# An attention and quantised feed-forward kernel on eight cores: the order of work around the softmax is changed

### Which function is being tuned?

```python
# x: (4, 512, 512), ctx: (4, 512, 256), all float32
query = ctx @ Wq.T + bq                      # 512 x 128 per batch
key = ctx @ Wk.T + bk
attention = softmax(query @ key.T, axis=-1)  # 512 x 512 per batch
x = x + layernorm(x) @ attention.T
def bitlinear(v, w):                         # 8-bit values in groups of 64, 1-bit weights
    s = max(abs(v), over each group of 64)
    q = round(v * 127 / s) * s / 127
    return q @ (sign(w) * mean(abs(w))).T
n = layernorm(x)
h = silu(bitlinear(n, w1)) * bitlinear(n, w2)    # 2048 wide
x = x + bitlinear(h, w3)
```

### Which lines change?

VectorE takes the statistics of both blocks of x ahead of the first maximum, and divides the softmax rows 0 and 1 itself as well as 2; GpSimd keeps row 3. The exponential of block 2 now comes behind ScalarE's first copy to `pt`, and its copy of block 3 ahead of the first sign. Half of the values' products on the second block are issued behind the third turning, and some filler products on zeros move. ScalarE sums the second half of weight chunk 0 and VectorE the first half of chunk 2, where each had the other's. Near the end ScalarE takes the sign of chunk 9 and the first hidden copy ahead of the work on chunk 10. The first and second gate products have a low part ahead of a high part, and one low store on VectorE comes ahead of a maximum.

```diff
--- before.py
+++ after.py
@@ -299,12 +299,10 @@
                 nc.gpsimd.tensor_tensor(bounds[:, t, :], var_eps[:, t, :], powers[:], ALU.pow)._wait_ge(
                     var_done, t + 1).then_inc(bounds_done, 1)
 
-            normalise(0)
-            normalise(1)
             take_x_rstd(0)
+            take_x_rstd(1)
+            shift_x(0)
             normalise(3)
-            shift_x(0)
-            take_x_rstd(1)
             shift_x(1)
             take_bounds(0)
             take_bounds(1)
@@ -340,7 +338,7 @@
                     mm = nc.tensor.transpose(PT_BANK[i][:, n * P:(n + 1) * P], probs[:, i, n * P:(n + 1) * P], ident[:])
                 mm.then_inc(probs_turned, 1)
 
-            def values(t, first, last):
+            def values(t, first, last, since=0, upto=NT):
 
                 if first == 0:
                     pe.wait_ge(xt_loaded, 16)
@@ -352,11 +350,11 @@
                     pe.wait_ge(exp_done, 2 * t + part + 1)
                 for i in range(first, last + 1):
                     pe.wait_ge(pt_ready[i], 1)
-                for n in range(NT):
+                for n in range(since, upto):
                     mm = nc.tensor.matmul(VALUE_BANK[t][part][:, lo - base:hi - base], xt[:, t, n, :],
                                           pt[:, n, lo:hi], start=(lo == base and n == 0),
                                           stop=(hi == end and n == NT - 1))
-                if hi == end:
+                if hi == end and upto == NT:
                     mm.then_inc(values_done[t], 1)
 
             def sum_scale(i):
@@ -475,23 +473,24 @@
             pe.wait_ge(ident_ready, 2)
             pe.wait_ge(consts_ready, 6)
             turn_probs(0)
-            keep_warm(1, bank[0])
             turn_probs(1)
             values(0, 0, 0)
+            values(0, 1, 1, upto=NT // 2)
             turn_probs(2)
-            values(0, 1, 1)
+            values(0, 1, 1, since=NT // 2)
             turn_probs(3)
             values(0, 2, 2)
             values(0, 3, 3)
             values(1, 0, 1)
             values(1, 2, 3)
             turn_input(0, 0)
+            keep_warm(1, bank[2])
             turn_input(0, 1)
-            keep_warm(2, bank[2])
+            keep_warm(1, bank[2])
             project(0, GATE, HI)
             project(1, GATE, HI)
+            project(0, GATE, LO)
             project(2, GATE, HI)
-            project(0, GATE, LO)
             project(1, GATE, LO)
             turn_input(1, 0)
             turn_input(1, 1)
@@ -619,17 +618,17 @@
             store_queries(1)
             take_exp(0)
             take_exp(1)
+            store_pt(0)
             take_exp(2)
-            store_pt(0)
             take_exp(3)
             nc.scalar.activation(spare_col[:, 1:2], warm[:, 0:1], ACT.Silu)
+            store_pt(3)
             take_sign(0, 0)
-            store_pt(3)
             take_sign(1, 0)
             sum_abs(0, 0)
             take_sign(0, 1)
-            sum_abs_first(2, 0)
-            take_sign(2, 0, after_sum=True)
+            sum_abs(0, 1)
+            take_sign(2, 0)
             start_sign(1, 1)
             store_input_hi(0, 0)
             store_input_hi(0, 1)
@@ -655,10 +654,10 @@
             take_sign(7, after_sum=True)
             take_sign(8)
             take_silu(6)
+            take_sign(9)
+            store_hidden_hi(0)
             sum_abs_first(10)
-            store_hidden_hi(0)
             take_sign(10, after_sum=True)
-            take_sign(9)
             store_hidden_hi(1)
             sum_abs_first(11)
             store_hidden_hi(2)
@@ -891,28 +890,30 @@
             nc.vector.memset(warm[:], 0.0).then_inc(warm_ready, 1)
 
             nc.vector.tensor_scalar(kt[:], K_BANK[:], wkb[:, CT * D:], None, ALU.add)._wait_ge(k_done, 1).then_inc(k_ready, 1)
+            take_x_stats(0)
+            take_x_stats(1)
             take_max(0)
+            take_x_mean(0)
+            take_x_mean(1)
+            take_x_var(0)
+            take_x_var(1)
             take_max(1)
             invert(0)
+            normalise(0)
             take_max(2)
             invert(1)
-            take_x_stats(0)
+            normalise(1)
             take_max(3)
-            take_x_mean(0)
+            take_x_shift(0)
+            store_pt(1)
             invert(2)
-            take_x_var(0)
             normalise(2)
-            store_pt(1)
+            take_x_shift(1)
             invert(3)
-            take_x_shift(0)
-            take_x_stats(1)
-            take_x_mean(1)
             store_pt(2)
-            take_x_var(1)
             add_values(0, 0)
             take_low(0, 0)
             take_stats(0, 0)
-            take_x_shift(1)
             add_values(0, 1)
             take_top(0, 0)
             take_top(0, 1)
@@ -941,8 +942,8 @@
             take_mean(1)
             centre()
             take_var(1)
+            store_input_lo(0, 1)
             find_centred_max()
-            store_input_lo(0, 1)
             invert_input_max(1)
             bound_inverse(1)
             set_input_step(1)
@@ -950,7 +951,7 @@
             round_centred(1)
             dequantise_input(1, 0)
             dequantise_input(1, 1)
-            sum_abs(0, 1)
+            sum_abs(2, 0)
             sum_abs(2, 1)
             sum_abs(3, 0)
             store_input_lo(1, 0)
```

### What did one profiled run look like?

How to read it: one execution, slowest core, us unless ns; L and a number is a source line. 1 busy time by engine, 2 the same in 40 slices (tenths; PEclk the granted TensorE clock), 3 DMA queues, 4 the chain that set the end, 5 groups by cost and what they waited for, 6 DMA issues and landing times.

```text
span 78.9 us, 1328 instructions; the slowest of 8 cores (77.4 to 78.9 us)
## 1 busy us (share of the span) xinstructions
PE 73.6 (93%) x370; PEld 53.7 (68%) x370; DVE 59.6 (75%) x143; ACT 55.2 (70%) x73; POOL 7.4 (9%) x21
## 2 busy tenths in 40 slices
PE   2999999999996999999999999999989999999960
PEld 2994776689984658456567636776854888888850
DVE  0000036899999999959999999749999999983860
ACT  0600053799999999999999997499999998204000
POOL 5000000649340040000000000000000000000000
PEclk9999999999999999999999999999999999999999
DMA  0998999999999998199999899700000000000043
GB/s 0 221 222 245 301 316 332 307 353 370 328 303 320 345 361 312 46 295 316 208 312 312 274 312 283 312 33 0 0 0 8 0 0 0 0 0 0 4 142 124
DMA packets 3174, 15.02 MB, mean 190 GB/s; under 512 B 352, under 2 KB 1120, under 8 KB 1632
## 3 DMA queue, kind: packets, MB, share of 16 engines
q1 hardware_dynamic: 2880, 14.42, 58.2%
q10 hardware_dynamic: 288, 0.52, 2.1%
HBM read 14.42 MB, written 0.52 MB: 189 GB/s over the span
## 4 chain that ended last, share of the span: by engine, by line
PE 40%; ACT 22%; DVE 19%; DMA 11%; issue 5%; DVEq 0%; SPq 0%
PE bank L444 14%; DMA raw<-w_t 11%; ACT sign L560 10%; PE bank L316 7%; ACT sign L582 4%; PE bank L414 4%; PE bank L334 3%; PE bank L320 3%; ACT raw L577 3%; PE bank L428 2%; ACT hid L602 2%; PE bank L325 2%; PE bank L401 2%; DVE xs L730 2%; DVE nmax L704 2%
## 5 line engine op out<-in xcount | busy, mean ns | idle before, releaser
L560 ACT ACTIVATE sign<-raw 128x2048 fp32r<-128x2048 f32 (+1 forms) x15 | 22.5, 1511 | 0.1
L401 PE MATMUL bank<-sign,in_lo 128*128 128x512 f32 x64 | 18.0, 419 | 0.0
L401 PE MATMUL bank<-sign,in_hi 128*128 128x512 bf16 x64 | 16.0, 388 | 0.0
L401 PEld LDWEIGHTS bank<-sign,in_lo 128*128 128x128 f32 x64 | 11.7, 188 | 3.0
L401 PEld LDWEIGHTS bank<-sign,in_hi 128*128 128x128 f16 x64 | 5.7, 98 | 7.6 <-issue 1.6
L678 DVE TENSOR_REDUCE abs_sums<-raw 128x1 f32<-128x1024 f32 (+1 forms) x6 | 10.2, 1747 | 0.0
L316 PEld LDWEIGHTS bank<-warm 128*128 128x128 f32 x40 | 7.5, 254 | 3.0 <-issue 2.9
L316 PE MATMUL bank<-warm 128*128 128x128 f32 x40 | 7.9, 344 | 1.5 <-DVE warm L891 1.5
L582 ACT ACTIVATE sign<-raw 128x2048 fp32r<-128x2048 f32 (+1 forms) x5 | 7.9, 1572 | 1.6 <-DMA raw<-w_t 1.6
L608 ACT CAST hid_hi<-bank 128x512 fp32r<-128x512 f32 x8 | 4.7, 581 | 4.8 <-PE bank L414 4.7
L444 PE MATMUL bank<-sign,hid_lo 128*128 128x512 f32 x28 | 7.9, 406 | 0.0
(11 more groups left out here) (84 smaller groups left out, 101.9 us busy)
## 6 DMA issues: line engine op xcount, KB each, us to landing
raw<-w_t SPq DMA_DIRECT2D x12, 1024.0 KB, 12.6
ctxt<-ctx_t ACTq DMA_DIRECT2D x2, 256.0 KB, 4.3
xt<-x_t SPq DMA_DIRECT2D x1, 512.0 KB, 7.0
xs<-x_rows SPq DMA_DIRECT2D x1, 512.0 KB, 8.7
out<-xs SPq DMA_DIRECT2D x4, 128.0 KB, 1.8
wkb<-wk_b SPq DMA_DIRECT2D x1, 128.5 KB, 2.7
wqb<-wq_b SPq DMA_DIRECT2D x1, 128.5 KB, 5.2
```

The costliest lines, as they stand in the source:

```text
L401: mm = nc.tensor.matmul(PROJ_BANK[(u, y)][:], (in_hi, in_lo)[part][:, t, k, :], upper_halves(signs) if part == HI else signs, start=(k == ...
L560: nc.scalar.activation(sign[j][:, cols_of(j, h)], raw[j % RING][:, cols_of(j, h)], ACT.Sign)._wait_ge(raw_loaded[j % RING], 16 * (j // RIN ...
```

### How fast was the old version?

| | before |
|---|---|
| median of 3 runs (lowest to highest) | 79.98 us (79.71 to 80.43) |
| time of the profiled execution | 80.44 us |
| span of the profiled execution, slowest core | 78.9 us (the cores: 77.4 to 78.9) |
| granted TensorE clock, mean | 0.998 to 1.000 on all cores |
| PE (TensorE matmul) busy | 73.6 us, 93% |
| DVE (VectorE) busy | 59.6 us, 75% |
| ACT (ScalarE) busy | 55.2 us, 70% |
| POOL (GpSimd) busy | 7.4 us, 9% |
| chain that ended last, share of the span | PE 40%, ACT 22%, DVE 19%, DMA 11%, issue 5% |

### What was expected?

VectorE was taken as the chain up to 26 us, then TensorE almost without pause to the end; +1.0 us at the high copy less 0.6 us returned gave +0.4 us, 80.4 us, range 79.3 to 81.2 us.

### What happened to the run time?

New time over old: 1.0096, so slower.

The changed kernel took 80.94 us (median of 4 runs, 80.73 to 81.19) against 79.86 us before (4 runs, 79.71 to 80.43). The measured ratio is 1.0096, with a 95% interval of 1.0049 to 1.0143; the two medians alone give 1.0135, which lies inside it. So the change costs 0.8 to 1.1 us. The profiled execution took 81.09 us with a span of 79.3 us; the eight cores' spans are 78.2 to 79.3 us (77.4 to 78.9 before), at a granted clock of 0.997 to 1.000.

A forecast was written before the change was run, and what follows sets the result against it.

The forecast's parts named there:

- The high copy about 1.0 us later: ScalarE's first copy of the rounded input expected at 26.9 us, 1.0 us later, delaying the projections by as much.
- x lands at 11.1 us and makes the first maximum 0.5 us late: VectorE's statistics wait for x and end at about 12.5 us; first maximum some 0.5 us later than 12.10 us.
- The third exponential late by the statistics, by two divisions between the maxima and by a copy ahead of it: ScalarE's softmax: divisions of about 0.48 us each and a 0.6 us copy move it from 14.99 to near 16.3 us.
- 0.6 us of it comes back, as ScalarE's wait for a chunk of weights and TensorE's small pauses take it up: Late in the kernel: ScalarE's 1.58 us wait absorbs its delay; TensorE's 0.36 us of pauses before 58.09 us close.
- The exchanged sums let one transfer begin earlier, and no more: Weight transfers: one begins earlier, but the following ones still hang on ScalarE's later sums; no size given.
- The strongest way to a faster kernel: ScalarE's copies not held up, projections start earlier, reordered end adds 0.5 us: 79.0 us; faster by over 1%: chance 0.23.

### Why the time fell within the range, and where the prediction was wrong

The forecast was 80.4 us, with 79.3 to 81.2 us as the range; 80.94 us was measured. The sum was 1.0 us of delay at the high copy of the input (ScalarE's first copy of the turned, rounded input, from which the projections start), less 0.6 us that comes back later: +0.4 us. Measured were +0.8 us by the ratio of 1.0096 and +1.1 us by the medians, about twice the forecast or more, and the time stayed within 1% of before only just.

The main cause of the slower time is the new order of ScalarE's work around the softmax: a copy of turned probabilities ahead of the third exponential, and the last copy ahead of the first sign of the weights. Each makes ScalarE wait for TensorE with independent work behind it. Put alone into the kernel before, this order made it 1.64% slower (1.22 to 2.06%), more than the whole change (0.96%).

With x loaded ahead of the turned x in the changed kernel, taking this order back out brought the ratio from 1.0113 to 1.0035 and the high copy from 16.62 to 16.16 us after the start of VectorE's copy of the keys (15.95 us in the kernel before). All times below that are called on the scale are counted from that start. With x still loaded late, taking the order out brought the ratio only from 1.0096 to 1.0074, and those intervals overlap. Either of the two places alone costs about as much as both: with x loaded first and one of them put back, the high copy stayed at 16.60 or 16.57 us, so undoing only one gains nothing there.

- **The high copy about 1.0 us later.** The size was right: 1.01 us in the median over the cores. That its parts add up to it is in part luck: the new order of ScalarE alone made it 1.34 us later in the kernel before, and the wait for x, which the forecast counted in full, was partly hidden. In the profiled core the ScalarE steps were forecast at 16.3 us (third exponential), 17.2 (fourth), 19.9 (last copy) and 26.9 (high copy); the trace has 16.50, 17.18, 20.23 and 27.25 us.
- **x lands at 11.1 us and makes the first maximum 0.5 us late.** The mechanism holds, the size varies by core: in the changed kernel's profile VectorE waited 0.48 to 1.28 us for x on all eight cores, and the first maximum came 0.25 to 1.06 us late. I had drawn the chain from this to the exponentials as if it were passed on in full. It is not: TensorE was still on the energies, so the first turning of probabilities starts at 5.23 us on the scale in the kernel before and at 5.22 to 5.24 us on seven of the changed kernel's eight cores. With the wait removed, the third exponential stayed at 6.35 us and ScalarE's change of tables behind the exponentials at 7.82 us. The wait delays the third and fourth turnings instead, and so the last copy (9.94 us with it in the median, 9.60 us without). With x's statistics moved alone, the kernel before took 0.37% more (-0.05 to 0.8%). What the wait for x costs on top of ScalarE's order is 0.34 us at the end in the medians of the traces and about 0.15 us in the mean core span; the ratio did not show it (1.0113 without the wait, 1.0096 with it, the intervals overlapping).
- **The third exponential late by the statistics, by two divisions between the maxima and by a copy ahead of it.** Wrong in part: with ScalarE's order alone in the kernel before, and neither statistics nor divisions moved, the third exponential already started at 6.35 us on the scale (5.08 us before) and the table load at 7.82 us, as in the whole change. The place behind the copy suffices. In the kernel before that order cost 1.27 us to the end, in the changed kernel with x loaded first only 0.31 us (66.58 against 66.27 us). The traces show where the two part: in the first case the fourth turning starts at 9.56 us in place of 8.90, since VectorE waited 0.79 us for the third exponential; in the second it starts at 8.93 us against 8.91. There VectorE copies block 1 before it needs that exponential, and the third turning starts at 8.01 us with either order. That this place of the copy is what hides the delay is argued from the rows; no run moved it alone.
- **0.6 us of it comes back, as ScalarE's wait for a chunk of weights and TensorE's small pauses take it up.** This is the term that was wrong. I read it from the slowest core, where the first hidden copy had waited for the transfer of chunk 10; that core does get 0.96 us back (its last addition ended at 66.88 us before and at 67.10 us after, though its high copy is 1.18 us later). But on four of the eight cores of before nothing of such a wait reached the end: two had none, and two waited 0.58 and 0.69 us and still ended at 65.98 us. From the high copy to the end it is 50.03 us there and 49.96 us in the changed kernel, so next to nothing returns, 0.07 us. Moving the sign of chunk 9 and the first hidden copy ahead of chunk 10, alone, made the kernel before 0.29% faster (0.04 to 0.54%), some 0.2 us. With 0.2 us in the sum in place of 0.6, it would have been 80.8 us.
- **The exchanged sums let one transfer begin earlier, and no more.** Right by the trace: the eighth chunk is issued at 25.95 us in place of 31.79 us, but the next not before 35.83 us, and the slices of DMA activity have their hole at 36 to 38 us in place of 32 to 34 us. The strongest way to a faster kernel that I named, 79.0 us, needed copies that do not hold ScalarE up; both held it up, in the profiled core by 0.59 and 0.76 us.

What is left, 0.16 us of mean core span and 0.21 us at the high copy with x loaded first and ScalarE's order back, was not taken apart by a run. It is the net cost of everything else in the change: the place of the statistics, the divisions on VectorE, TensorE's order, the exchanged sums, and the late part of ScalarE's order, which gives a little back. In the traces the third turning is later there (8.01 us on the scale, 7.57 us before), since VectorE copies block 1 before it divides row 2; that this is the cause is argued from the rows, not shown.

### What carries over to other kernels?

An engine that works in written order should not be given a wait for another engine while independent work stands behind it; put the independent operation first. Two such waits in a row need not add up (here 16.60, 16.57 and, with both, 16.62 us against 16.16 us), so undo them together before judging either. Count such a shift at the last point where all cores agree, and on all cores: the slowest core of one profile may have a wait of its own that makes the change look cheaper than it is. Work moved out of one engine's chain does not by itself pay: here, with x landed in time and ScalarE's order back, VectorE's rounded input was ready for turning at 15.15 us in place of 14.94, and moving the statistics alone did not make the kernel before faster (0.37% slower, -0.05 to 0.8%).

### What did the runs show of the hardware that was not expected?

Counted from the first operation behind the loads, the cores of an undisturbed execution agree within 0.02 us over 66.6 us, up to the last addition (66.57 to 66.59 us on eight cores with x loaded first), so a move of 0.1 us can be read from one profile although the times of a kernel vary by 0.5 us or more.

The place of a transfer among others showed in its time to landing: the 512 KB of x, issued at 2.4 us behind the turned x, landed after 8.2 to 9.3 us on the eight cores of the changed kernel and after 7.9 to 8.7 us in the kernel before; issued at 2.0 us ahead of it, it landed after 6.4 to 8.1 us on the cores of the four kernels with x loaded first.

ScalarE's switch of tables took 1.28 us for the load, and the whole switch took 1.31 us: in the changed kernel the load began at 17.97 us, 0.01 us after the last reading of the exponential's sum ended (17.75 us and 0.21 us), and the next operation began at 19.27 us. The Trainium skill, page "ScalarE: Activation LUTs", section "What ACT_TABLE_LOAD costs", states about 1283 ns for the load, with which the trace agrees, and a drain of about 1380 ns beside it, which no row of this trace shows as idle time; the measurement decides. The same section says that activations one behind the other overlap by about 93 ns; the signs here do, with 1.04 us each and the next operation 0.95 us behind the start (22.87 us after 21.92 us in the kernel before).
